# Residual product kept in PSUM, pad fill on ScalarE, and four reorderings in a conditioned sequence block on eight cores

## The diff under test

In ff_residual the gated product of the first three chunks is written back into the PSUM bank that it was read from, and the add reads it there; the last chunk still goes through SBUF. The next chunk's output product then waits for the add instead of the multiply. The zero fill of v_all's pads moves from GpSimd to ScalarE, behind the first unit. GpSimd does the norm root and wait of chunk 1 ahead of all four W2 low parts instead of behind the first of them; gate rows 2 and 3 and the gated projection bias move behind the second key norm; add_bias(3) moves ahead of the first rotation. On VectorE part_u(1) and the mods move ahead of part_h(0, 2). On ScalarE the key columns of chunk 2 go ahead of the last gelu. TensorE waits for the W2 low parts one by one inside ff_out.

```diff
--- before.py
+++ after.py
@@ -667,21 +667,16 @@
                 xx = chunk(c)
                 g.tensor_tensor(out=xx, in0=xx, in1=out_bias[:, 0, :].unsqueeze(1).to_broadcast([P, OT, D]), op=AD).then_inc(x_biased, 1)
 
-            pool.wait_ge(w2_high, 1)
-            w2_low(0, 1)
             rstd("ff", 1)
             applied("ff", 1)
-            w2_low(1, 4)
+            pool.wait_ge(w2_high, 1)
+            w2_low(0, 4)
             rstd("ff", 2)
             pool.wait_ge(ld_rows, 16)
             gate_bias(1)
             pool.wait_ge(ld_brow, 16)
             gated_bias(0)
             add_bias(0)
-            applied("ff", 2)
-            gate_bias(2)
-            gate_bias(3)
-            gated_bias(1)
             add_bias(1)
 
 
@@ -741,16 +736,16 @@
                 g.memset(slot_view(z)[:, :, SLOTS:, :], 1.0).then_inc(tails_set, 1)
             applied("ff", 3)
             add_bias(2)
-            pool.wait_ge(w1_parted, 4)
-            pool.wait_ge(w2_parted, 4)
-            pool.wait_ge(h_ready, HP)
-            g.memset(v_all[:, :, :, DH:2 * DH], 0.0).then_inc(v_ones_set, 1)
-            pool.wait_ge(v_ones_set, 1)
-            g.memset(v_all[:, :, :, DH:DH + 1], 1.0).then_inc(v_ones_set, 1)
+            pool.wait_ge(qrstd_ready, 1)
+            add_bias(3)
             rotate(0)
             rstd("k", 1)
             applied("k", 1)
-            add_bias(3)
+            pool.wait_ge(v_ones_set, 1)
+            g.memset(v_all[:, :, :, DH:DH + 1], 1.0).then_inc(v_ones_set, 1)
+            gate_bias(2)
+            gate_bias(3)
+            gated_bias(1)
             low_part(0)
             rotate(1)
             rstd("k", 2)
@@ -888,12 +883,13 @@
             def ff_residual(c):
                 dve.wait_ge(ff_out_ready, c + 1)
                 dve.wait_ge(gates_done, 1)
-                v.tensor_tensor(out=ff_gated[:, :, :], in0=FF_OUT.rearrange("p (a d) -> p a d", a=OT),
-                                in1=gate[:, 1, :].unsqueeze(1).to_broadcast([P, OT, D]), op=M).then_inc(ff_out_taken, 1)
+                bank = FF_OUT.rearrange("p (a d) -> p a d", a=OT)
+                product = bank if c < NCH - 1 else ff_gated[:, :, :]
+                v.tensor_tensor(out=product, in0=bank, in1=gate[:, 1, :].unsqueeze(1).to_broadcast([P, OT, D]), op=M).then_inc(ff_out_taken, 1)
                 dve.wait_ge(x_biased, c + 1)
                 dve.wait_ge(ff_out_taken, c + 1)
                 xx = chunk(c)
-                v.tensor_tensor(out=xx, in0=xx, in1=ff_gated[:, :, :], op=AD).then_inc(x_upd, 1)
+                v.tensor_tensor(out=xx, in0=xx, in1=product, op=AD).then_inc(x_upd, 1)
                 dve.wait_ge(x_upd, c + 1)
 
             def pick(q):
@@ -1098,9 +1094,9 @@
             norm_apply("ff", 1)
             norm_stats("ff", 2)
             part_h(0, 1)
-            part_h(0, 2)
             take_mods(14, 22, FF_OUT, 4)
             part_u(1)
+            part_h(0, 2)
             part_h(0, 3)
             norm_apply("ff", 2)
             refill(3)
@@ -1607,6 +1603,13 @@
             act.wait_ge(s5_out_ready, NCH)
             unit_in(0)
 
+
+            act.wait_ge(w1_parted, 4)
+            act.wait_ge(w2_parted, 4)
+            act.wait_ge(h_ready, HP)
+            pads = v_all[:, :, :, DH:2 * DH]
+            a.activation(pads, zeros_bf[:, 0:1].unsqueeze(2).unsqueeze(3).to_broadcast(list(pads.shape)), ACT.Copy).then_inc(v_ones_set, 1)
+
             high(2, 0)
             gelu(2, 1)
             ff_columns(3)
@@ -1626,8 +1629,8 @@
             high(3, 1)
             gelu(3, 2)
             high(3, 2)
+            k_columns(2)
             gelu(3, 3)
-            k_columns(2)
             high_part(OWN_AT)
             high(3, 3)
             mid_part(1)
@@ -1803,11 +1806,12 @@
 
             def ff_out(c, j, ks=range(FC)):
                 if j == 0:
-                    reach(pe, ff_out_taken, c)
+                    reach(pe, x_upd, c)
                 tk = slice(j * P, (j + 1) * P)
                 for k in ks:
                     if j == 0 and k % 2 == 0:
                         pe.wait_ge(h_parted, HP * c + k // 2 + 1)
+                        pe.wait_ge(w2_parted, k // 2 + 1)
                     for i, (h, w) in enumerate(((h_hi, w2_hi), (h_hi, w2_lo), (h_lo, w2_hi))):
                         ins = mm(FF_OUT[:, j * D:(j + 1) * D], h[:, k, tk], w[:, k, :], start=(k == 0 and i == 0), stop=(k == FC - 1 and i == 2))
                 if j == OT - 1 and FC - 1 in ks:
@@ -1931,7 +1935,7 @@
             gate_rows(P67[:, D:2 * D], w_ada, silu_b, 5).then_inc(gates_mm, 1)
             pe.wait_ge(w1_parted, 4)
             hidden(1, 0, 1)
-            pe.wait_ge(w2_parted, 4)
+            pe.wait_ge(mods_used, 4)
             ff_out(0, 0)
             ff_out(0, 1)
```

## What the kernel has to compute

```python
# layer 0
y = y + gate_a * s5(ln(y) * (1 + scale_a) + shift_a)
y_mod = (ln(y) * (1 + scale_c) + shift_c) * (1 + scale_ff) + shift_ff
h = gelu(y_mod @ W1 + b1)                 # 256 -> 1024
y = y + gate_ff * (h @ W2 + b2)           # 1024 -> 256
# layer 1, 16 heads of 16
x_mod = rms(x) * (1 + scale_msa) + shift_msa
q, k, v = split(x_mod @ qkv_w)
q, k = rope(rms(q, lnq_w), rms(k, lnk_w), pos)
x = x + gate_msa * (softmax(q @ k.T / 4) @ v @ proj_w + proj_b)
x = x + gate_mlp * ((silu(h @ w1) * (h @ w3)) @ w2)   # h: modulated rms(x)
```

## The kernel as it stood

| | |
|---|---|
| median of 3 runs | 210.67 us |
| profiled execution, own time | 210.79 us |
| its span (slowest core) | 209.0 us; cores 206.8 to 209.0 us |
| busy share: PE, DVE, ACT, POOL | 92%, 76%, 56%, 37% |
| chain that ended last | PE 44%, DVE 33%, issue 9%, POOL 7%, ACT 4% |
| granted TensorE clock | 1.0 (0.998 on core 7) |

### Its profile

The page is one execution under the profiler, slowest core; times in us unless marked ns, Lnnn a source line. Parts: engine busy times, 40 slices in busy tenths (PEclk is TensorE's granted clock), DMA queues, the critical chain, the costliest instruction groups (busy, mean ns, idle before and its releaser), DMA issues.

```text
span 209.0 us, 3766 instructions; the slowest of 8 cores (206.8 to 209.0 us)
## 1 busy us (share of the span) xinstructions
PE 191.9 (92%) x1378; PEld 135.5 (65%) x1378; DVE 158.9 (76%) x368; ACT 116.0 (56%) x195; POOL 77.1 (37%) x113
## 2 busy tenths in 40 slices
PE   8997989798899998999799899798999999999994
PEld 2456677677799697689767565344455455644993
DVE  3989989778848598979898889899989968216222
ACT  6055963448518717662796675435675778754120
POOL 5128101668999758325752853106000000001000
PEclk9999999999999999999999999999999999999999
DMA  5999997100000000037009019290000000000001
GB/s 95 269 328 233 258 331 194 66 0 0 2 3 2 0 0 3 0 63 141 0 0 187 17 28 176 43 348 26 1 0 3 1 3 1 3 0 2 3 0 50
DMA packets 19586, 15.04 MB, mean 72 GB/s; under 512 B 13488, under 2 KB 17008, under 8 KB 19568
## 3 DMA queue, kind: packets, MB, share of 16 engines
q1 hardware_dynamic: 19568, 14.80, 27.8%
HBM read 11.38 MB, written 0.26 MB: 56 GB/s over the span
## 4 chain that ended last, share of the span: by engine, by line
PE 44%; DVE 33%; issue 9%; POOL 7%; ACT 4%; DMA 1%; POOLq 0%; SPq 0%; DVEq 0%; ACTq 0%
DVE pmax L1262 7%; PE P L2025 6%; PE P L1718 5%; PE P L2012 5%; PE P L1970 4%; PE P L1800 3%; POOL nrm L606 3%; PE P L1812 3%; PE P L1772 3%; PE P L2155 2%; DVE h_lo L1069 2%; DVE bn L847 2%; POOL s_buf L715 2%; PE P L1708 2%; PE P L1829 2%
## 5 line engine op out<-in xcount | busy, mean ns | idle before, releaser
L1262 DVE TENSOR_REDUCE pmax<-P 128x1 f32<-128x512 f32 x64 | 40.3, 681 | 3.4 <-PE P L1970 3.1
L1673 ACT ACTIVATE s_buf<-P 128x1024 f32<-128x1024 f32 x32 | 31.0, 1022 | 13.6 <-PE P L2012 13.6
L1718 PE MATMUL P<-zeros_bf 128*128 128x512 bf16 x97 | 27.3, 416 | 1.2 <-DVE zeros_bf L943 1.0
L1970 PE MATMUL P<-work,q_st 96*128 96x512 bf16 x64 | 20.6, 382 | 3.0 <-DVE pmax L1262 1.2
L1491 ACT ACTIVATE s_buf<-P,small 128x256 f32<-128x256 f32 x32 | 13.4, 470 | 12.6 <-PE P L1785 5.2
L1812 PE MATMUL P<-w_hi,h_hi 128*128 128x256 f32 x64 | 19.2, 300 | 0.0
L1718 PEld LDWEIGHTS P<-zeros_bf 128*128 128x128 bf16 x97 | 10.0, 106 | 13.1 <-issue 4.3
L1812 PE MATMUL P<-w_lo,h_hi 128*128 128x256 f32 x64 | 18.1, 283 | 0.0
L1812 PE MATMUL P<-w_hi,h_lo 128*128 128x256 f32 x64 | 18.1, 283 | 0.0
L1499 ACT ACTIVATE h_hi<-s_buf 128x512 fp32r<-128x512 f32 x16 | 9.8, 628 | 14.8 <-PE P L1812 14.6
L2025 PE MATMUL P<-s_buf,v_all 128*32 128x256 f32 x256 | 17.1, 385 | 0.2 <-ACT s_buf L1673 0.2
(11 more groups left out here) (255 smaller groups left out, 432.0 us busy)
## 6 DMA issues: line engine op xcount, KB each, us to landing
v_all<-in_L_cond_W SPq DMA_DIRECT2D x2, 1024.0 KB, 19.4
work<-in_L_cond_adaln_w SPq DMA_DIRECT2D x1, 1536.0 KB, 24.4
s_buf<-in_L_cond_w_w SPq DMA_DIRECT2D x2, 640.0 KB, 8.2
work<-in_L_cond_Wm SPq DMA_DIRECT2D x1, 768.0 KB, 9.7
w_qkv<-in_L_cond_qkv_w SPq DMA_DIRECT2D x1, 768.0 KB, 15.0
s_buf<-in_L_cond_w_w SPq DMA_DIRECT2D x1, 704.0 KB, 6.2
x_tok<-in_x SPq DMA_DIRECT2D x2, 256.0 KB, 5.5
work<-in_L_cond_Wm SPq DMA_DIRECT2D x1, 512.0 KB, 6.0
```

The lines of the kernel that those rows point to most:

```text
L1262: v.tensor_reduce(out=pmax[:, m, hd, t, half:half + 1], in_=bank, axis=AX.X, op=ALU.max).then_inc(bank_used, 1)
L1673: a.activation(probs[:, b % PROBS, :], (P01, P23)[b % 2][:, :], ACT.Exp).then_inc(p_ready, 1)
L1718: mm(bank, zeros_bf[:, :], zeros_bf[:, :].unsqueeze(1).to_broadcast([P, BANK // P, P]), start=True, stop=True)
L1970: return mm(bank, q_st[0:SP_ROWS, h, t * P:(t + 1) * P], k_st[0:SP_ROWS, h, half * BANK:(half + 1) * BANK], start=True, stop=True)
```

## On the chip

New time over old: 0.9847, so faster.

| | before | after |
|---|---|---|
| median, runs of one session | 210.82 us (4 runs) | 207.55 us (207.47 to 207.67, 4 runs) |
| ratio, with its 95% interval | | 0.9847 [0.983, 0.9864] |
| span of the slowest core in the profile | 209.0 us (core 7) | 205.9 us (core 0) |
| spans of all cores | 206.8 to 209.0 us | 205.0 to 205.9 us |

A forecast was written before the change was run, and what follows sets the result against it. TensorE was taken to set the pace from 54 to 118 us, waiting for VectorE. Gains of 0.5, 0.9, 1.1, 0.5 and 0.2, less 0.2, gave 3.0 us off 210.67: 207.7 us, range 206.3 to 209.7.

The forecast's parts named there:

- Third and fourth wait: TensorE ahead of the second and third key norms' transposes (84.01, 102.00), idle 1.32 and 0.70 us; 1.1 and 0.5 counted.
- Second wait: TensorE ahead of the third hidden product at 54.81, idle 0.90 us; part_u earlier and partial W2 waits return 0.9.
- First wait: TensorE ahead of the transposes at 49.31, idle 0.55 us; W2 low part leaves the pick, up to 0.97, counted 0.5.
- the gate rows: Gate biases, 2.7 us of GpSimd, move to about 84 us beside VectorE's low parts, slack 1.1; 0.2 us taken off.
- The key columns: Key columns moved ahead on ScalarE only trade places there; 0.2 us counted as gain.

## Afterwards

### Why the total was right, and what the prediction did not see

The change took 3.27 us off (210.82 to 207.55 us, ratio 0.9847 [0.983, 0.9864]); 207.7 was forecast, in a range of 206.3 to 209.7.

**The main cause** is as forecast: TensorE sets the pace between 54 and 118 us, and it had waited at a few places for norms and splits of VectorE that were held up by GpSimd running beside them or standing ahead of them in a chain. Idle time of TensorE ahead of four such places was 0.55, 0.90, 1.32 and 0.70 us in the trace before, on the slowest core, and only 0.21 us at the last of them is shown after.

Times are counted here from the start of one VectorE instruction, the pick (a scalar_tensor_tensor that adds the last chunk, masked, into x_own; it starts at 43.85 us on the slowest core). Counted so, the three slowest cores gained 1.60 us by the first output product, which stands behind the first two waits; 1.16 more by the residual multiply of chunk 2 (of its output product with the gate, on VectorE), behind the third; and 0.48 by that of the last chunk, behind the fourth. Forecast were 1.4 (0.5 and 0.9), 1.1 and 0.5. The other five cores gained 0.46, 1.18 and 0.48.

Each piece was also undone alone in the changed kernel. Delays are those at the residual multiply of the last chunk:

- the gated residual product in PSUM: 0.81 us there, 208.35 us with it back in SBUF
- the pad fill on ScalarE: 0.78 us, 208.27 us with it back on GpSimd
- gate rows 2 and 3 and the gated bias moved back in GpSimd's list: 0.80 us, 208.54 us with them at the front
- part_u ahead of a low part of h: 0.47 us, 208.14 us with the old order
- the W2 low part behind the norm root: 0.45 us on two cores and nothing on six, 207.63 us with one part ahead again, which the time does not tell from 207.55

**Third and fourth wait: right in mechanism and size.** The prediction gave 1.1 us to the second key norm (a faster residual add of chunk 1, and a small tensor_scalar no longer held by the fill) and 0.5 to the third (the add of chunk 2). With the product in SBUF the residual multiply of chunk 2 came 0.38 us later and with the fill on GpSimd 0.72, together 1.1; by the last chunk's the product had cost a further 0.43. One detail was off: undone, chunk 2's add stayed at 0.69 us. GpSimd's rotation beside it took 2.13 us in place of 1.41, and the square sum behind the add took 0.95 in place of 0.41.

The rows agree with the Trainium skill, page "SBUF — State Buffer", section "Who interferes with whom": a VectorE instruction with two SBUF inputs contends with a GpSimd instruction that reads SBUF, one with a single SBUF input outside the 2-port modes does not, and in a clash the second to issue blocks until the first is done. The add took 1.16 us beside the rotation with its product in SBUF and 0.69 with it in PSUM. The section also says that an instruction that only writes does not disturb one with two SBUF inputs, while a tensor_scalar can enter a 2-port mode and then contends with GpSimd. The 128x32 tensor_scalar, started 0.54 us after a memset of 1.81 us, took 1.30 us and ended 0.03 behind it; alone it takes 0.18.

**Second wait: right in cause; its size depends on the core.** 0.9 us were given to part_u's new place, from the wait of 0.90 us in the slowest core's trace, and with the old order alone put back every core lost 0.47. Five of the eight cores had waited about 0.56 us there. The other three, the slowest among them, had waited 0.90, as their VectorE list was late already (first wait, below).

**First wait: a race, not a rule.** The prediction took the pick of 1.89 us beside a W2 low part as given and booked 0.5 us for moving that part. On five cores of that run the pick took 0.75 us and GpSimd's low parts 0.53 us longer: these cores won the race, and TensorE had no wait ahead of the transposes at all; the 0.55 us stood only on the three cores that had lost it. There the size was near: with the low part put back ahead in the changed kernel, two cores lost the race, TensorE waited 0.56 us for the norm, and they ran 0.45 us later.

The first two waits are worth more together than one by one. At the first output product the old W2 order alone cost a losing core 0.44 us and the old part_u order alone 0.46, but the losing cores of the kernel before, which had both, were 1.60 later; none of the other edits moved this point by more than 0.09. In the changed kernel VectorE idles 1.42 us ahead of u_lo, its low part of u, which takes up most of one delay but not of both. No run undid exactly these two together.

**The step that failed: what the W2 low parts and the gate rows do to the rest of GpSimd's list.** The prediction booked the new W2 order as a gain only. The edit alone, in the kernel before, ends the race on all cores and yet took 210.89 us against 210.62 (ratio 1.0015 [1.0006, 1.0025]). It starts the root of the first key norm, at the end of GpSimd's front list, 1.2 us later than on a core that had won the race, and TensorE then waited 0.93 us for that norm: at the residual multiply of chunk 1 every core was as late (34.72 us behind the pick's start) as a loser of before (34.67), where a winner had been at 33.54.

For the gate rows the prediction looked at where they went (84 us, beside VectorE's low parts) and took 0.2 us off: the wrong sign. It did not ask what they had stood in front of. At their old place their 2.7 us stood ahead of the bias and tables and of the first key norm's root: TensorE waited 1.06 us for that norm in the changed kernel with only this undone, and that kernel was 1.0 us slower. In the kernel before TensorE had no wait there, since without the W2 parts moved the root came just in time. The two edits belong together; gate rows moved alone, in the kernel before, were not tried. At their new place they did hold VectorE (a low part, a sum and a cast took 1.22, 1.22 and 1.37 us), but it still idled 1.13 us ahead of its next reduction.

So the sum came out right in part by luck: a cost of about 1 us that was not foreseen and a gain of about 1 us that was not foreseen cancelled. With the gate rows left in place the change took 208.54 us.

**The key columns**, put at 0.2 us, gave nothing that can be seen: a kernel with them, add_bias(3) and the partial waits in their old places kept its multiplies of the last three chunks within 0.02 us of one with all three in the new ones, both with the gate rows at the front. The three were not tried one by one.

### What to carry to other kernels

When an edit moves work within one engine's list, price both ends: what it will run beside, and what it has stood in front of. A wait that does not exist in the trace can appear as soon as a second edit makes that list later.

Before a long instruction of the slowest core is booked as a loss, look at the same instruction on the other cores. Where it is long on some and short on others, two engines race for something, and the page shows the side of the slowest core.

Undoing one edit at a time understates edits that use up the same idle time. Here two orders cost under 0.5 us each when undone alone, and 1.60 us stood where both were old.

An elementwise result that is read again at once can stay in the PSUM bank it came from if the bank's next user can wait that long: here the next output product came 10 us after the add of chunk 1 had ended, and that add took 0.69 us beside GpSimd in place of 1.16.

### What the hardware showed beyond the forecast

The race is decided by a very small lead. The first W2 low part, the last of five low parts in a row on GpSimd, and the pick came due almost together, with the same program on all cores: the five began 5.67 us ahead of the pick on core 0, which won, and 5.68 on core 7, which lost. Three of eight lost in the profiled execution of the kernel before (two of eight with that order put back into the changed one). Winning cost GpSimd 0.53 us, losing cost VectorE 1.14, and the difference ran through to the end: 165.13 us against 164.05 behind the pick's start.

The square sum of VectorE, which reads one SBUF tile as both inputs, is held by GpSimd like a sum of two tiles: 0.42 us alone, 0.84 to 0.95 beside the rotation, 1.52 beside a bias add.
